# A decoder on one core: the state-space scan's products and sums move from GpSimd to VectorE and TensorE, a probability copy moves to ScalarE, and the order of all stages is written out

## The chip, the cores and the metric

The kernel runs on one core of a Trainium2 chip. The metric is the device time of one execution in microseconds, the median of several runs. A core has TensorE (PE, matrix products into PSUM banks), VectorE (DVE), ScalarE (ACT) and GpSimd (POOL), each with its own in-order queue of instructions, and SyncE (SP), which here issues DMAs. Engines wait for each other through semaphores.

## The reference

Four batches of 256 tokens, 256 features, two decoder layers, each sublayer followed by a residual add and a layer norm:

```
x = LN(x + attn0(x))          # attention over the 4 batch entries, per token
x = LN(x + ssm(ctx, z=x))     # selective scan over 256 positions, 16 states
x = LN(x + moe0(x))           # top 2 of 8 small experts
x = LN(x + attn1(x))          # causal attention, 16 heads, rotary positions
x = LN(x + xattn(x, ctx))     # cross-attention, 16 heads of 128
x = LN(x + moe1(x))           # top 1 of 8 experts with capacity, plus a shared one
```

The scan, for each batch, each of 256 channels and each of 16 states n, is

```
state_t = state_(t-1) * exp(delta_t * A_n) + (delta_t * u_t) * B_n,t
y_t     = sum over n of state_n,t * C_n,t ;  y = (y + D*u) * silu(z)
```

## The kernel before

All is fp32. Channels or tokens lie on the 128 partitions. Work is cut into stages, each for one batch b: ssm_front (input projection, convolution, delta), attn0, ssm (the scan), moe0, attn1, xattn, and fold once (products of weights that make cross-attention cheaper). Every engine's program has one generator for each stage; each `yield` ends a step. `run_layers` advances the generators in one common order of steps, the same on all engines, so the order of a stage's step fixes its place in each engine's queue. Before, that order came from `PLAN`, which gives each stage a begin and a length; steps are spread evenly and sorted.

The scan stage handles one state n after the other as a 128x512 tile (two channel halves of 256 positions). Rows B_n and C_n come by DMA, broadcast to all partitions, into a ring of four buffers `bc_all` (SP's `load_bc`; a buffer is refilled once the output product that read it is done). Per state:

- ScalarE: `decay` = exp(delta * A_n), two instructions (L1295)
- input product `drive` = du * B_n: VectorE for batch 0 (L916), GpSimd for batches 1 to 3 (L1496)
- VectorE: the scan itself (L926), into one of three `state` buffers
- output product `state` *= C_n: VectorE for even n (L935), GpSimd for odd n (L1503)
- sum into `y_sum`: GpSimd, 15 per batch (L1515)

`decay` and `drive` have two buffers. A scan waits until the sum of three states earlier has read its buffer. After the 16 states VectorE adds D*u (L943), multiplies by silu(z) (L947), TensorE transposes y (L483) and VectorE normalizes (L809 is the last step of each norm; GpSimd supplies the root, L1464).

Cross-attention runs one head per two steps in a software pipeline: TensorE makes queries (L686), scores (L671), transposes of the probabilities (L680), values (L662) and output (L653), through three PSUM banks `x_psum` in rotation; the accumulator has a bank of its own, `o_psum`. VectorE masks and reduces the scores (L1100), takes reciprocals (L1091) and copies the transposed probabilities out of PSUM (L1109). ScalarE drains queries and values (the helper L1216), takes exponentials (L1398) and scales the probabilities (L1405).

L1033 masks keys by head in attn1, L874 and L892 multiply in attn0, L854 and L857 to L859 are of ssm_front. L456 is attn0's projection, L591 attn1's scores, L633 and L634 the fold.

Of the kernel before, what the change touches and what calls it, by code (L numbers as in the profile page):

```python
# [28 lines left out]
P = 128  # L29
# [21 lines left out]
def last():  # L51

    return _LAST[-1]
# [67 lines left out]
class Engine:  # L121
# [15 lines left out]
PLAN = (  # L137
    ("ssm_front", 0, 0, 33),
    ("attn0", 0, 0, 48),
    ("ssm_front", 1, 33, 22),  # L140
    ("ssm", 0, 37, 49),
    ("attn0", 1, 50, 33),
    ("ssm_front", 2, 55, 26),
    ("fold", 0, 86, 72),
    ("ssm_front", 3, 89, 18),
    ("attn0", 2, 91, 39),
    ("moe0", 0, 92, 15),
    ("ssm", 1, 94, 88),
    ("attn1", 0, 105, 61),
    ("attn0", 3, 130, 33),  # L150
    ("xattn", 0, 168, 112),
    ("moe0", 1, 182, 41),
    ("ssm", 2, 182, 95),
    ("attn1", 1, 222, 57),
    ("ssm", 3, 281, 100),
    ("moe0", 2, 284, 46),
    ("xattn", 1, 286, 103),
    ("attn1", 2, 334, 47),
    ("moe0", 3, 385, 32),
    ("xattn", 2, 389, 117),  # L160
    ("attn1", 3, 417, 62),
    ("xattn", 3, 533, 86),
)


def run_layers(**stages):


    running = [stages[name](b) for name, b, _, _ in PLAN]
    steps = sorted((begin + (n + 0.5) * length / STEPS[name], i)  # L170
                   for i, (name, _, begin, length) in enumerate(PLAN) for n in range(STEPS[name]))
    for _, i in steps:
        next(running[i])
    assert all(next(stage, None) is None for stage in running)


def decoder(nc, a, out):
    ctx = ExitStack()
    with ctx:
# [55 lines left out]
        def arena(name, words):  # L235
# [126 lines left out]
            bc_stored0 bc_stored1 bc_stored2 bc_stored3 ld_mask ld_ctx drive_ready seen_even seen_odd y_added  # L362
# [14 lines left out]

        def seen(k):

            return sg["seen_odd" if k % 2 else "seen_even"].nth(k // 2)  # L380

        def added(k):

            return sg["y_added"].nth(k // DS * (DS - 1) + max(k % DS - 1, 0))
# [18 lines left out]
        def _(eng):  # L403
# [375 lines left out]
        def _(eng):  # L779
# [124 lines left out]
            def ssm(b):  # L904
# [3 lines left out]
                scanned = {}  # L908
                driven = {}
                for i in range(DS + 2):  # L910
                    if i < DS and not b:

                        v.wait_ge(*bc_here(i))
                        if i >= NB:
                            v.wait_ge(*scanned[i - NB])
                        V.tensor_tensor(drive[:, i % NB, :, :], du[:, :, b, :],  # L916
                                        bc_all[:, i % NBC, 0, :].unsqueeze(1).broadcast_to([P, 2, S]),
                                        ALU.mult).then_inc(*sg["dve_step"].inc())
                        driven[i] = last()
                    if 1 <= i <= DS:  # L920
                        k = b * DS + i - 1
                        v.wait_ge(*sg["decay_ready"].nth(2 * k + 1))
                        v.wait_ge(*(sg["drive_ready"].nth(k - DS) if b else driven[k]))
# [6 lines left out]
                        scanned[k] = last()  # L930
                    if i >= 2 and not i % 2:
                        k = b * DS + i - 2
                        v.wait_ge(*bc_here(k))
                        v.wait_ge(*scanned[k])
                        V.tensor_tensor(state[:, k % NSTATE, :, :], state[:, k % NSTATE, :, :],  # L935
                                        bc_all[:, k % NBC, 1, :].unsqueeze(1).broadcast_to([P, 2, S]),
                                        ALU.mult).then_inc(*sg["seen_even"].inc())
                    yield
                yield

                v.wait_ge(*sg["y_added"].nth((b + 1) * (DS - 1) - 1))
                for et in range(2):
                    V.scalar_tensor_tensor(y_sum[:, et, :], u[:, et, b, :], ssm_p[:, et, 6:7], y_sum[:, et, :],  # L943
                                           ALU.mult, ALU.add).then_inc(*sg["dve_step"].inc())
# [134 lines left out]
            def xattn(b):  # L1079
# [6 lines left out]
                for i in range(XH + 5):  # L1086
# [124 lines left out]
        def _(eng):  # L1211
# [167 lines left out]
            def xattn(b):  # L1379
                drain(xx_feat[:, :, :], "x4t", b, ring=x_psum)  # L1380
                yield
                for i in range(XH + 5):
# [5 lines left out]
                    yield  # L1388
                    if i < XH:
# [10 lines left out]
                    if 2 <= i < XH + 2:  # L1400
                        h = i - 2
                        j = h % NX
                        act.wait_ge(*sg["xinv_ready"].nth(b * XH + h))
                        for qt in range(2):
                            A(px[:, j, qt, :], px[:, j, qt, :], ACT.Copy,  # L1405
                              scale=x_inv[:, j, qt:qt + 1]).then_inc(*sg["pn_ready"].inc())
# [42 lines left out]
        def _(eng):  # L1449
# [37 lines left out]
            def ssm(b):  # L1487

                pool.wait_ge(*sg["delta_ready"].nth(b))
                for n in range(DS + 3):  # L1490
                    k = b * DS + n
                    if n < DS and b:
                        pool.wait_ge(*bc_here(k))
                        if k >= NB:
# [3 lines left out]
                                        ALU.mult).then_inc(*sg["drive_ready"].inc())  # L1498
                    if n >= 3 and n % 2 and n < DS + 2:
                        j = k - 2  # L1500
                        pool.wait_ge(*bc_here(j))
                        pool.wait_ge(*sg["decay_used"].nth(j))
                        G.tensor_tensor(state[:, j % NSTATE, :, :], state[:, j % NSTATE, :, :],  # L1503
                                        bc_all[:, j % NBC, 1, :].unsqueeze(1).broadcast_to([P, 2, S]),
                                        ALU.mult).then_inc(*sg["seen_odd"].inc())
                    if n >= 4:
                        k -= 3
                        pool.wait_ge(*seen(k))
                        if n == 4:
                            pool.wait_ge(*seen(k - 1))  # L1510
                        if b and n == 4:
                            pool.wait_ge(*psum.full("yt", b - 1))
                        if n > 4:
                            pool.wait_ge(*sg["y_added"].nth(b * (DS - 1) + n - 5))
                        G.tensor_tensor(y_sum[:, :, :],  # L1515
                                        state[:, (k - 1) % NSTATE, :, :] if n == 4 else y_sum[:, :, :],
                                        state[:, k % NSTATE, :, :], ALU.add).then_inc(*sg["y_added"].inc())
# [223 lines left out]
```

## Time and profile before

| | us |
|---|---|
| median of 3 runs (785.33 to 786.75) | 785.64 |
| the profiled execution | 789.05 |
| its span, first to last instruction | 787.0 |
| PE busy | 607.9 (77%) |
| PE weight loads busy | 438.5 (56%) |
| DVE busy | 511.5 (65%) |
| ACT busy | 381.0 (48%) |
| POOL busy | 247.6 (31%) |
| mean granted TensorE clock | 0.873 of full speed |

PE's busy time comes from pipelined matrix products whose ends are modelled. An fp32 matrix product shows as two records. Weight loads (PEld) overlap the products. Records of one engine can overlap by some hundredths of a microsecond.

### The profile page before, as it was taken

To read this page: it belongs to the slowest core of one execution; us is meant where nothing else is said; L and a number is where in the kernel's file an instruction comes from. 1 tells how busy PE (TensorE), PEld (TensorE's weight loads), DVE (VectorE), ACT (ScalarE), POOL (GpSimd) and SP (SyncE) were. 2 spreads that over 40 slices of the span, in tenths; PEclk is the share of its full clock that TensorE was granted. 3 is DMA by queue.
4 is the path that set the end of the run, shared out by engine and by line. 5 is a ranking of instruction groups with operands and counts; after the bars stand their busy time and mean duration, and the time that the engine had idled before them with its cause. 6 is when DMAs were issued, how large, how long until landed. Compare 5 with 4: busy or idle time off the path is not lost.

```text
span 787.0 us, 8901 instructions
## 1 busy us (share of the span) xinstructions
PE 607.9 (77%) x2900; PEld 438.5 (56%) x2900; DVE 511.5 (65%) x1125; ACT 381.0 (48%) x1024; POOL 247.6 (31%) x194
## 2 busy tenths in 40 slices
PE   4555336666665988898688999799999899997980
PEld 2333123344344766566466666657777688753980
DVE  1699998889897799765978783746434443331315
ACT  1663435235632756685374588245774466430120
POOL 0036461537573387520586430100000000012005
PEclk9767657588875899999789999999999999998995
DMA  8722210312113121110122000000001600043013
GB/s 310 271 70 53 56 53 3 81 40 41 35 19 87 28 61 47 40 42 1 27 59 49 27 1 1 1 1 0 1 1 57 278 1 1 15 174 100 14 41 107
DMA packets 27453, 45.15 MB, mean 57 GB/s; under 512 B 4200, under 2 KB 24448, under 8 KB 26496
## 3 DMA queue, kind: packets, MB, share of 16 engines
q1 hardware_dynamic: 26064, 41.34, 17.4%
q0 software_dynamic: 768, 2.10, 0.9%
q10 hardware_dynamic: 576, 1.15, 0.4%
q8 instruction: 23, 0.38, 0.2%
q14 instruction: 22, 0.18, 0.1%
HBM read 41.30 MB, written 4.33 MB: 58 GB/s over the span
## 4 chain that ended last, share of the span: by engine, by line
PE 46%; DVE 27%; issue 10%; ACT 6%; POOL 5%; DMA 5%; SPq 0%; POOLq 0%; DVEq 0%; ACTq 0%
PE x_psum L686 6%; PE x_psum L671 5%; DVE state L926 5%; PE x_psum L662 5%; PE o_psum L653 5%; PE psum L591 3%; PE psum L766 3%; PE x_psum L680 3%; DVE arena_one L1033 2%; PE x_psum L715 2%; DVE state L935 2%; DVE x_tok L809 2%; DMA bc_all<-bc_dram 2%; ACT arena_two L1398 2%; PE psum L420 2%
## 5 line engine op out<-in xcount | busy, mean ns | idle before, releaser
L1216 ACT ACTIVATE arena_two<-x_psum 128x256 f32<-128x256 f32 x160 | 58.9, 383 | 114.4 <-PE x_psum L686 89.6
L1464 POOL TENSOR_TENSOR ln_rs<-ln_var,half_neg 128x2 f32<-128x2 f32 x24 | 19.5, 813 | 282.2 <-DVE ln_var L800 282.1
L926 DVE TENSOR_TENSOR_SCAN state<-decay,drive 128x512 f32<-128x512 f32 x64 | 93.4, 1460 | 4.0 <-POOL y_sum L1515 3.1
L1496 POOL TENSOR_TENSOR drive<-du,bc_all 128x512 f32<-128x512 f32 x48 | 67.7, 1414 | 81.8 <-DVE state L926 79.6
L1515 POOL TENSOR_TENSOR y_sum<-y_sum,state 128x512 f32<-128x512 f32 x56 | 86.3, 1541 | 1.3
L662 PE MATMUL x_psum<-arena_two 128*128 128x256 f32 x256 | 69.2, 393 | 11.3 <-DVE arena_two L1109 10.9
L686 PE MATMUL x_psum<-xx_feat,arena_two 128*128 128x256 f32 x256 | 73.4, 413 | 5.3 <-ACT xx_feat L1216 3.5
L671 PE MATMUL x_psum<-ctx_t,arena_two 128*128 128x256 f32 x256 | 72.0, 406 | 5.6 <-ACT arena_two L1216 5.5
L1398 ACT ACTIVATE arena_two<-arena_two 128x256 f32<-128x256 f32 x128 | 63.6, 501 | 22.2 <-DVE arena_two L1100 22.1
L1100 DVE CUSTOM_DVE_ANT_0 arena_two<-x_psum,arena_two 128x256 f32<-128x256 f32 x128 | 48.9, 418 | 34.2 <-PE x_psum L671 33.6
L1295 ACT ACTIVATE decay<-delta,a_neg 128x255 f32<-128x255 f32 x128 | 57.3, 500 | 23.2 <-DVE state L926 23.2
L653 PE MATMUL o_psum<-arena_two 128*128 128x256 f32 x256 | 67.0, 384 | 1.8 <-ACT arena_two L1216 1.6
L662 PEld LDWEIGHTS x_psum<-arena_two 128*128 128x128 f32 x256 | 47.4, 192 | 25.2 <-DVE arena_two L1109 19.1
L1503 POOL TENSOR_TENSOR state<-state,bc_all 128x512 f32<-128x512 f32 x32 | 48.6, 1519 | 37.8 <-DVE state L926 37.8
L671 PEld LDWEIGHTS x_psum<-ctx_t,arena_two 128*128 128x128 f32 x256 | 48.9, 200 | 19.5 <-ACT arena_two L1216 9.6
L1405 ACT ACTIVATE arena_two<-arena_two 128x256 f32<-128x256 f32 x128 | 57.4, 498 | 0.0
L686 PEld LDWEIGHTS x_psum<-xx_feat,arena_two 128*128 128x128 f32 x256 | 49.0, 209 | 12.7 <-ACT xx_feat L1216 4.3
L653 PEld LDWEIGHTS o_psum<-arena_two 128*128 128x128 f32 x256 | 46.5, 190 | 13.7 <-issue 5.3
L1109 DVE COPY arena_two<-x_psum 128x512 f32<-128x512 f32 x64 | 43.9, 685 | 13.8 <-PE x_psum L680 13.8
L1216 ACT ACTIVATE arena_one<-psum 128x512 f32<-128x512 f32 (+1 forms) x80 | 41.3, 550 | 22.4 <-PE psum L429 14.0
L680 PE MATMUL x_psum<-ident,arena_two 128*128 128x128 f32 x256 | 40.2, 281 | 6.8 <-ACT arena_two L1405 6.7
L591 PE MATMUL psum<-arena_one 128*128 128x512 f32 x64 | 35.4, 648 | 11.8 <-ACT arena_one L1345 10.4
(217 smaller groups left out, 1129.1 us busy)
## 6 DMA issues: line engine op xcount, KB each, us to landing
bc_all<-bc_dram SPq DMA_DIRECT2D x64, 256.0 KB, 4.5
arena_one<-in_w SPq DMA_DIRECT2D x2, 2816.0 KB, 14.6
arena_two<-in_w SPq DMA_DIRECT2D x1, 3072.0 KB, 10.6
arena_two<-in_wx_q SPq DMA_DIRECT2D x1, 2048.0 KB, 10.3
arena_two<-in_wx_o SPq DMA_DIRECT2D x1, 2048.0 KB, 16.8
arena_one<-in_x_t SPq DMA_DIRECT2D x1, 1024.0 KB, 6.3
x_tok<-in_x SPq DMA_DIRECT2D x1, 1024.0 KB, 8.3
delta<-xd_dram SPq DMA_DIRECT2D x1, 1024.0 KB, 5.3
```

What stands on the lines that cost most here:

```text
L591: mm(ps[:, :], q_feat[:, g // 2, P:S], k_head[:, g % 2, 2 * i:2 * i + 2, :], start=True, stop=False)
L653: ins = mm(acc[:, qt * D:(qt + 1) * D], ox_feat[:, h % 2, qt * P:(qt + 1) * P], m_o[:, h, :], start=(h == 0 and qt == 0), stop=(h == XH - ...
L662: ins = mm(ps[:, 0:S], ctx_tok[:, 2 * b + kt, :], px_t[:, h % 2, kt, :], start=(kt == 0), stop=(kt == 1))
L671: ins = mm(ps[:, qt * S:(qt + 1) * S], qx_feat[:, h % 2, qt * P:(qt + 1) * P], ctx_t[:, b * S:(b + 1) * S], start=True, stop=True)
L680: ins = tr(ps[:, kt * S + qt * P:kt * S + (qt + 1) * P], px[:, h % NX, qt, kt * P:(kt + 1) * P], ident[:, :])
L686: ins = mm(ps[:, 0:S], m_q[:, i, k, :], xx_feat[:, k, :], start=(k == 0), stop=(k == KD - 1))
L926: V.tensor_tensor_scan(state[:, k % NSTATE, :, :].rearrange("p e s -> p (e s)"), decay[:, k % NB, :, :].rearrange("p e s -> p (e s)"), dri ...
L1216: return A(dst, src, ACT.Copy).then_inc(*(signal or sg["act_step"]).inc())
L1398: A(px[:, j, qt, :], px[:, j, qt, :], ACT.Exp, bias=x_nmax[:, j, qt:qt + 1], scale=-1.0, accum_out=x_sum[:, j, qt:qt + 1]).then_inc(*sg["s ...
L1405: A(px[:, j, qt, :], px[:, j, qt, :], ACT.Copy, scale=x_inv[:, j, qt:qt + 1]).then_inc(*sg["pn_ready"].inc())
L1496: G.tensor_tensor(drive[:, k % NB, :, :], du[:, :, b, :], bc_all[:, k % NBC, 0, :].unsqueeze(1).broadcast_to([P, 2, S]), ALU.mult).then_in ...
L1515: G.tensor_tensor(y_sum[:, :, :], state[:, (k - 1) % NSTATE, :, :] if n == 4 else y_sum[:, :, :], state[:, k % NSTATE, :, :], ALU.add).the ...
```

## The change

Each batch's scan now names an engine for each of three jobs: `DRIVE` and `SEEN` (input and output products) are VectorE for all batches, `ADD` (the sum) is TensorE for batch 0 and VectorE for batches 1 to 3. TensorE's sum is a product with the identity that accumulates in the `o_psum` bank; VectorE then reads y from there. GpSimd keeps, of the scan, the product `du` and the roots. The copy of transposed probabilities moves from VectorE to ScalarE, and ScalarE's scaling of the probabilities stands ahead of the query drain and the exponentials in a step. `PLAN` is replaced by `ORDER`, a list of stage, batch and number of steps, read from first to last. Cut to its core (the wait conditions that only rename semaphores are left out):

```diff
-PLAN = (
-    ("ssm_front", 0, 0, 33),
-    ("attn0", 0, 0, 48),
...
-    ("xattn", 3, 533, 86),
-)
+ORDER = """
+    ssm_front 0 7, ssm_front 1 1, attn0 0 5, ssm_front 1 1, attn0 0 3, fold 0 2, ssm_front 1 1, ssm 0 3,
+    attn0 1 1, fold 0 1, ssm 0 2, attn0 1 1, fold 0 1, ssm 0 2, fold 0 2, ssm 0 2, ssm_front 1 1, ssm 0 1,
+    attn0 1 1, ssm 0 2, ssm_front 1 1, ssm 0 2, attn0 1 1, ssm 0 1, attn0 1 1, ssm 0 1, attn0 1 1, ssm 0 2,
+    ssm_front 1 1, ssm 0 2, ssm_front 1 1, ssm_front 2 2, ssm 0 2, attn0 1 1, ssm_front 2 2, attn0 1 1,
+    ssm 0 1, ssm 1 2, moe0 0 1, ssm_front 2 1, ssm 1 2, ssm_front 2 2, moe0 0 1, ssm 1 1, attn0 2 1,
...
+    attn0 2 1, ssm 1 1, attn1 0 1, ssm 1 1, moe0 1 1, attn0 3 2, moe0 1 1, attn1 0 1, moe0 1 2, attn0 3 1,
+    attn1 0 1, moe0 1 3, fold 0 1, moe0 1 1, attn1 0 3, attn0 3 1, moe0 1 2, attn1 0 1, attn0 3 2,
+    attn1 0 1, attn0 3 1, attn1 0 1, moe0 1 1, attn0 3 1, fold 0 1, attn1 0 2, attn1 1 2, xattn 0 3,
+    attn1 1 1, xattn 0 2, ssm 2 1, attn1 1 1, xattn 0 2, attn1 1 2, xattn 0 2, ssm 2 1, attn1 1 1,
...
+    xattn 0 1, ssm 3 1, xattn 0 1, moe0 2 1, xattn 0 3, xattn 1 4, moe0 2 1, xattn 1 1, moe0 2 1,
...
+    attn1 2 1, moe0 3 1, xattn 1 2, moe0 3 1, attn1 2 1, moe0 3 1, xattn 1 4, moe0 3 3, xattn 1 1,
+    moe0 3 3, xattn 1 2, xattn 2 1, moe0 3 1, xattn 2 5, moe0 3 1, xattn 2 2, attn1 3 1, xattn 2 1,
...
+    attn1 3 1, xattn 2 1, attn1 3 1, xattn 2 3, attn1 3 1, xattn 2 6, attn1 3 1, xattn 2 2, xattn 3 44
+"""
+NAMES = {"D": "dve", "P": "pool", "T": "pe"}
+DRIVE = "DDDD"
+SEEN = "DDDD"
+ADD = "TDDD"

 # TensorE, ssm(b)
-                for _ in range(DS + 5):
+                for i in range(DS + 5):
+                    if ADD[b] == "T" and 3 <= i < DS + 3:
+                        n = i - 3
+                        if n == 0:
+                            pe.wait_ge(*loaded("ld_const"))
+                        pe.wait_ge(*seen(b * DS + n))
+                        mm(o_psum.banks[0][:, :], ident[:, :], state[:, (b * DS + n) % NSTATE, :, :].rearrange("p e s -> p (e s)"),
+                           start=(n == 0), stop=(n == DS - 1)).then_inc(*sg["y_added_pe"].inc())
                     yield

 # VectorE, ssm(b)
+                for i in range(DS + 3):
+                    if i >= 4 and ADD[b] == "D":
+                        k = b * DS + i - 3
...
+                        V.tensor_tensor(y_sum[:, :, :],
+                                        state[:, (k - 1) % NSTATE, :, :] if i == 4 else y_sum[:, :, :],
+                                        state[:, k % NSTATE, :, :], ALU.add).then_inc(*sg["y_added_dve"].inc())
+                    if i < DS and DRIVE[b] == "D":
...
                     if 1 <= i <= DS:
...
+                    if 2 <= i < DS + 2 and SEEN[b] == "D":
...

 # VectorE, xattn(b)
-                    if 3 <= i < XH + 3:
-                        h = i - 3
-                        ps = x_psum.get(v, "pxt", b, h)
-                        if h >= 2:
-                            v.wait_ge(*x_psum.full("pvx", b, h - 2))
-                        V.tensor_copy(px_t[:, h % 2, :, :].rearrange("p a b -> p (a b)"),
-                                      ps[:, :]).then_inc(*x_psum.drain("pxt", b, h).inc())

 # ScalarE, xattn(b)
+                    if 2 <= i < XH + 2:
...
+                            A(px[:, j, qt, :], px[:, j, qt, :], ACT.Copy,
+                              scale=x_inv[:, j, qt:qt + 1]).then_inc(*sg["pn_ready"].inc())
+                    if 3 <= i < XH + 3:
+                        h = i - 3
+                        if h >= 2:
+                            act.wait_ge(*x_psum.full("pvx", b, h - 2))
+                        drain(px_t[:, h % 2, :, :], "pxt", b, h, ring=x_psum)
                     if i < XH:
```

## Rows read from the trace of the kernel before

**Rows 1.** Stretches: length, busy time (and count) by engine, PE clock, DMA share, GB/s.

```profile
38.00:118.00 80.00, 39.12 (x93) 21.80 (x94) 76.15 (x98) 35.66 (x69) 42.36 (x28) 0.67 0.23 59
118.00:244.00 126.00, 77.95 (x353) 49.48 (x353) 112.43 (x166) 55.62 (x138) 65.04 (x47) 0.74 0.19 44
244.00:379.00 135.00, 118.65 (x574) 88.44 (x575) 101.36 (x228) 82.06 (x227) 61.14 (x46) 0.90 0.15 35
379.00:507.00 128.00, 109.85 (x552) 80.45 (x550) 94.23 (x224) 75.60 (x219) 55.64 (x41) 0.94 0.11 25
507.00:615.00 108.00, 102.94 (x534) 75.88 (x535) 52.07 (x173) 61.16 (x184) 1.38 (x2) 0.98 0.08 30
615.00:684.00 69.00, 65.61 (x330) 54.74 (x329) 27.06 (x104) 39.56 (x129) 0.69 (x1) 1.00 0.12 51
```

The engines in it are PE, PEld, DVE, ACT and POOL, in this order.

**Rows 2.** Timeline of VectorE: start, duration, instruction, count.

```profile
114.18 0.73 DVE L809 TENSOR_SCALAR x_tok<-ln_r,ln_mv,ln_rs 128x256 f32<-128x256 f32 x2
...
118.31 2.62 DVE L809 TENSOR_SCALAR x_tok<-ln_r,ln_mv,ln_rs 128x256 f32<-128x256 f32 x2 [0.80 <-POOL ln_rs L1464]
...
135.63 1.20 DVE L926 TENSOR_TENSOR_SCAN state<-decay,drive 128x512 f32<-128x512 f32 x1
136.76 0.39 DVE L854 TENSOR_SCALAR arena_one<-arena_one 128x512 f32<-128x512 f32 x1
...
138.65 0.69 DVE L858 TENSOR_TENSOR arena_one<-du,arena_one 128x512 f32<-128x512 f32 x1
...
171.41 0.66 DVE L935 TENSOR_TENSOR state<-state,bc_all 128x512 f32<-128x512 f32 x1
...
191.54 1.13 DVE L1033 TENSOR_SCALAR arena_one<-arena_one,head_of 128x256 f32<-128x256 f32 x4
```

**Rows 3.** Timeline of GpSimd in the same stretch.

```profile
118.24 2.54 POOL L1496 TENSOR_TENSOR drive<-du,bc_all 128x512 f32<-128x512 f32 x2
```

**Rows 4.** VectorE's groups from 38 to 244: busy, mean ns, idle before.

```profile
L926 DVE TENSOR_TENSOR_SCAN state<-decay,drive 128x512 f32<-128x512 f32 x32 | 48.9, 1531 | 1.5 <-POOL y_sum L1515 1.3
...
L935 DVE TENSOR_TENSOR state<-state,bc_all 128x512 f32<-128x512 f32 x16 | 13.7, 857 | 0.0
L809 DVE TENSOR_SCALAR x_tok<-ln_r,ln_mv,ln_rs 128x256 f32<-128x256 f32 x14 | 12.3, 921 | 2.4 <-POOL ln_rs L1464 2.4
L1033 DVE TENSOR_SCALAR arena_one<-arena_one,head_of 128x256 f32<-128x256 f32 x16 | 11.9, 811 | 0.0
L892 DVE TENSOR_TENSOR arena_two<-arena_two 128x512 f32<-128x512 f32 (+2 forms) x6 | 10.7, 1781 | 0.1
L874 DVE TENSOR_TENSOR arena_two<-arena_two 128x512 f32<-128x512 f32 (+2 forms) x6 | 8.1, 1356 | 0.1
```

**Rows 5.** Groups of the whole span, by shape.

```profile
L1515 POOL TENSOR_TENSOR y_sum<-y_sum,state 128x512 f32<-128x512 f32 x56 | 86.3, 1541 | 1.3
L1496 POOL TENSOR_TENSOR drive<-du,bc_all 128x512 f32<-128x512 f32 x48 | 67.7, 1414 | 81.8 <-DVE state L926 79.6 <-DMA bc_all<-bc_dram 2.2
...
L1109 DVE COPY arena_two<-x_psum 128x512 f32<-128x512 f32 x64 | 43.9, 685 | 13.8 <-PE x_psum L680 13.8
...
L1216 ACT ACTIVATE arena_one<-psum 128x512 f32<-128x512 f32 x60 | 34.2, 605 | 20.3 <-PE psum L429 14.0 <-PE psum L412 6.3
```

**Rows 6.** TensorE's groups: three of the whole span, L456 from 38 to 118.

```profile
L591 PE MATMUL psum<-arena_one 128*128 128x512 f32 x64 | 35.4, 648 | 11.8 <-ACT arena_one L1345 10.4 <-ACT arena_one L1216 1.4
...
L633 PE MATMUL x_psum<-arena_two 128*128 128x128 f32 x64 | 12.3, 324 | 0.0
...
L634 PE MATMUL x_psum<-arena_two 128*128 128x256 f32 x32 | 11.5, 448 | 0.0
...
L456 PE MATMUL psum<-arena_one 128*128 128x512 f32 (+1 forms) x48 | 23.4, 651 | 6.4 <-ACT arena_two L1216 6.4
```

**Rows 7.** The chain of waits: start, duration, what.

```profile
24.27 8.35 DMA bc_dram<-arena_one
...
45.02 4.51 DMA bc_all<-bc_dram
```

More of the change, by code:

```diff
@@ L134 @@
 STEPS = {"ssm_front": 7, "attn0": 8, "ssm": DS + 7, "fold": 8, "moe0": 11, "attn1": 21, "xattn": 2 * (XH + 5) + 2}
-PLAN = (
-    ("ssm_front", 0, 0, 33),
-    ("attn0", 0, 0, 48),
[L140 to L161, printed above, removed]
-    ("xattn", 3, 533, 86),
-)
@@ L177, in decoder @@
+"""
[3 more added lines that the diff above has]
+ADD = "TDDD"
+def run_layers(**stages):
+    running = {}
+    for entry in ORDER.split(","):
+        name, b, steps = entry.split()
+        if (name, b) not in running:
+            running[name, b] = stages[name](int(b))
+        for _ in range(int(steps)):
+            next(running[name, b])
+    assert all(next(stage, None) is None for stage in running.values())
 def decoder(nc, a, out):
@@ L907, in ssm @@
                 v.wait_ge(*sg["decay_clear"].nth(0))
[L908 to L919, printed above, removed]
+                y = o_psum.banks[0][:, :].rearrange("p (e s) -> p e s", e=2) if ADD[b] == "T" else y_sum
+                for i in range(DS + 3):
+                    k = b * DS + i
+                    if i >= 4 and ADD[b] == "D":
+                        k = b * DS + i - 3
+                        v.wait_ge(*seen(k))
+                        if i == 4:
+                            v.wait_ge(*seen(k - 1))
+                            if b:
+                                v.wait_ge(*psum.full("yt", b - 1))
+                        else:
+                            v.wait_ge(*added(k - 1))
+                        V.tensor_tensor(y_sum[:, :, :],
+                                        state[:, (k - 1) % NSTATE, :, :] if i == 4 else y_sum[:, :, :],
+                                        state[:, k % NSTATE, :, :], ALU.add).then_inc(*sg["y_added_dve"].inc())
+                    if i < DS and DRIVE[b] == "D":
+                        k = b * DS + i
+                        v.wait_ge(*bc_here(k))
+                        if k >= NB:
+                            v.wait_ge(*sg["decay_used"].nth(k - NB))
+                        V.tensor_tensor(drive[:, k % NB, :, :], du[:, :, b, :],
+                                        bc_all[:, k % NBC, 0, :].unsqueeze(1).broadcast_to([P, 2, S]),
+                                        ALU.mult).then_inc(*sg["driven_dve"].inc())
                     if 1 <= i <= DS:
@@ L1489, in ssm @@
                 pool.wait_ge(*sg["delta_ready"].nth(b))
-                for n in range(DS + 3):
-                    k = b * DS + n
-                    if n < DS and b:
+                for i in range(DS + 3):
+                    k = b * DS + i
+                    if i < DS and DRIVE[b] == "P":
                         pool.wait_ge(*bc_here(k))
@@ L1497, in ssm @@
                                         bc_all[:, k % NBC, 0, :].unsqueeze(1).broadcast_to([P, 2, S]),
[L1498 to L1505, printed above, removed]
@@ L1508, in ssm @@
+                    if i >= 4 and ADD[b] == "P":
+                        k = b * DS + i - 3
                         pool.wait_ge(*seen(k))
-                        if n == 4:
+                        if i == 4:
                             pool.wait_ge(*seen(k - 1))
[L1511 to L1514, printed above, removed]
+                            if b:
+                                pool.wait_ge(*psum.full("yt", b - 1))
+                        else:
+                            pool.wait_ge(*added(k - 1))
```

77 lines of the change are left out of this document (49 added, 28 removed).

## The prediction

> **What bounds the kernel now.** I read the stretches first, because the average shares of the page (PE 77%, VectorE 65%) belong to no stretch in particular. [rows 1] cut the span at the milestones of the pipeline: 38 us is the first scan product, 118 the end of batch 0's scan stage, and from 244, 379, 507 and 615 the four cross-attention batches run one after another. The reader should see two regimes. From 38 to 244 VectorE is busy 76.15 + 112.43 = 188.6 of 206 us (91.6%), PE about half of it, and PE's granted clock is 0.67 and 0.74: VectorE sets the pace. From 244 to 684 PE has it: 118.65 of 135, 109.85 of 128, 102.94 of 108, 65.61 of 69, at a clock of 0.90 to 1.00. The last 103 us (routing and the experts) are outside the change. So the change pays only through VectorE's work ahead of 244, and through PE's idle time behind it, 16.35 + 18.15 + 5.1 + 3.4 us.
>
> Then the timeline of VectorE, for what its time consists of. The same instruction has two durations: a pair of L809 took 0.73 us at 114.18 and 2.62 at 118.31 [rows 2]. In the slow case POOL was inside two 128x512 tensor_tensor (118.24 to 120.78) [rows 3], in the fast one it was not. A scan with POOL quiet takes 1.20 us [rows 2]; its mean from 38 to 244 is 1.531 [rows 4]. VectorE's 91.6% is thus partly POOL's doing.
>
> **The change part by part.**
>
> *What VectorE loses and gains, over the run.* It takes over 48 input products that POOL ran at 1.414 us, the 32 odd output products, and 45 of the 60 sums that POOL ran at about 1.54 [rows 5]. Their price on VectorE is not in the trace for the sum; the nearest row is an add of two 128x512 SBUF tiles, 0.69 (L858 at 138.65) [rows 2], and I use it for input products and sums; the slow mean of L935, 0.857, bounds them above [rows 4], and the 0.39 of a one-tensor operation (L854) below [rows 2]. Products and sums: 48 x 0.69 + 32 x 0.66 + 45 x 0.69 = 85 us more. The copy of transposed probabilities, 43.9 us [rows 5], leaves. POOL keeps only one product per batch and the tiny roots.
>
> *VectorE from 38 to 244.* Relief when POOL falls quiet, from [rows 4] less the quiet prices of [rows 2]: 32 scans x (1.531 - 1.20) = 10.6; 16 L935 x (0.857 - 0.66) = 3.2; 14 L809 x (0.921 - 0.365) = 7.8; 16 L1033 x (0.811 - 1.13/4) = 8.4; L892 and L874, priced quiet as 0.69 x 768/512 = 1.03, 4.5 + 2.0. Sum 36.5. Added in that stretch: batch 1's 16 input products (11.0), the odd products of batches 0 and 1 (16 x 0.66 = 10.6), batch 1's 15 sums (10.4): 32. The order also pulls moe0 of batch 1 and the first two steps of attn1 of batch 1 ahead of cross-attention 0, because attn1's transpose stands before it in PE's queue. On PE I count 8 records of 512 columns (5.2 at L591's 0.648 [rows 6]), and 20 of 256 columns at half of it (6.5): 12 us; on VectorE I take the same 12, an estimate. So 188.6 - 36.5 + 32 + 12 = 196 us. At the old 91.6% that lasts 214 us: cross-attention 0 would start at 252, eight later than now. Bounds: 95% busy gives 244, 88% gives 261.
>
> *Batch 0's sums on PE.* 16 products with the identity, each 128x512 in fp32, so two records of 0.648 [rows 6]: 20.7 us. They stand in PE's queue in order, each waiting for VectorE's output product, and what is queued behind one (projections of attn0, the fold) waits too; VectorE's scan waits for the sum three products back. From 38 to 118 PE is busy 39.12 of 80 [rows 1]; with the sums and the half of the fold that the order places there (half of 12.3 + 11.5 [rows 6]), 71.7. It fits, barely. I charge 3 us, bounds 0 and 17 (worked out under the slower rival). The start of batch 0's scans can't come earlier: the store of its rows waits 8.35 us, to 32.62, behind the weights in one DMA queue [rows 7]. Nor can a step be shorter than the ring of four row buffers lets it: a refill takes 4.51 us [rows 7] and must fit into about one step plus what lies around it. The new scan step without fillers (0.69 + 1.20 + 0.66 = 2.55) is below that, so batch 0's stretch doesn't shrink by the relief; I therefore leave 91.6% rather than raise it. Cross-attention 0 at 255.
>
> *The copy on ScalarE.* 64 at about 0.605 [rows 5], 9.7 us per batch. In [rows 1] ScalarE is busy 82 of 135, 76 of 128, 61 of 108, 40 of 69; with 9.7 more no stretch comes above 75%, and the drain stands before the next query drain and the exponentials, one step earlier than PE needs the result. Cost nothing, PE being the cover; if ScalarE were late by the length of the drain every time, 16 x 0.6 = 10 us in the last batch, which runs alone. A gain is excluded there, since PE is already at 95%.
>
> *Cross-attention 0 to 3.* PE's work stays except for what was moved. Batch 0: 118.65 - 12 = 106.7. Batch 1: moe0 of batch 3 now stands in it, about 5 of PE by the same counting: 115. Batch 2: 98. Batch 3: 69 whole. The idle time: VectorE's slow keys, scans and norms end, but each scan step now has four operations, 3.25 us, ahead of the score reductions. VectorE's load is 101.36 of 135 and 94.23 of 128 now [rows 1]; by the prices above it gains 16 x (0.69 + 0.69) + 8 x 0.66 = 27 and loses 11 of copies and about as much relief. So the load hardly moves, its pieces get shorter. I take 12 us idle for batch 0, 11 for batch 1, 5 for batch 2: 118.7 + 126 + 103 + 69 = 416.7 against 440.
>
> A busy PE row may hide room. LDWEIGHTS are busy 88.44 of 135, 80.45 of 128, 75.88 of 108 but 54.74 of 69 in the last batch [rows 1]: 66, 63, 70 and 79%. "Perfetto Trace Analysis" of the Trainium skill, section Identifying the Most-Contended Engine, says that matmul busy time misjudges the distance to the limit, since matmuls are pipelined, and that the weight loads' share should be used instead. The rows agree as far as a share of 79% is reached here at all; what it would do is the second rival.
>
> Sum: 255 + 416.7 = 671.7 against 684, 12.3 us less. The profiled execution took 789.05 us, 2.05 outside its span of 787.0, so 776.7 on its own; the median of the runs lies 3.4 lower, at 785.64, and I carry the difference over: 773.
>
> **The rivals.**
>
> *The idle time goes.* If POOL's delays cause it, batches 0 and 1 fall to batch 2's 5 us and the sums on PE cost nothing: 252 + 111.7 + 120 + 103 + 69 = 655.7, or 757 us. For it: the slow instructions of [rows 2, 4] sit in chains that PE waits for. Against: in-order queues wait on each other for other reasons as well.
>
> *PE has far more room.* If all batches reach the last one's weight-load share of 79%, they take 111.5 + 101.5 + 95.7 + 69 = 378: 252 + 378 = 630, or 732 us. Against it: attn1 has 512-column matmuls, with less loading per column [rows 6].
>
> *Nothing is gained.* Idle time stays as now: 123 + 133 + 103 + 69 = 428, from 255: 683, or 785.
>
> *Slower: VectorE's scan step blocks the scores.* Per head a step grows from a scan, half a product and a copy (2.2 us) to 3.25, so by 1.0 us. Where PE waits for the score reduction behind it a third of the time, 32 heads cost 11 us on top of the idle time as now: 439 from 255, 694, so 796 us. It decides from the point where VectorE's busy share in batches 0 and 1 passes some 90% and PE's idle time is ended by the reduction. A milder neighbour: batch 0's sums stick behind PE's projections. Three such blocks take 23.4 us [rows 6], 7.8 each, with a fold step of 3 behind two of them, against 5.1 us of two scan steps: up to 17 us. Then 269 + 416.7 = 685.7, or 787.
>
> **How the numbers follow.** Forecast 46% (763 to 783), idle time gone 20%, far more room 6%, nothing 7%, slower 21%. About 0.2%, 1.6 us, is what a measurement here can tell from no change. So faster 0.72, same 0.07, slower 0.21. The range reaches through the first rival and its neighbourhood (745) and to the slower rival (798); it leaves out most of the 6% below and some of the slower cases above.
>
> **What would show it.** VectorE's scans, keys and norms should all stand at their quiet durations, 1.20, 0.28 and 0.37 us, and POOL under 40 us busy. Cross-attention 0 should start at 250 to 260, later than 244, and its batches 0 and 1 end in under 120 and 128 us. The sums on PE should show no scan that waits for them above 3 us. The prediction is wrong if the start comes later than 265, if added products cost more than 0.75, if batch 3 alone exceeds 72 us (ScalarE's drain on the path), or if PE's idle time in batches 0 and 1 is ended mostly by VectorE's reductions.

## The result: 727.10 us, and where the time went

The changed kernel takes 727.10 us (median, 726.68 to 727.21) against 786.19 for the kernel before beside it: a ratio of 0.9242, 95% interval 0.9220 to 0.9265. The prediction said faster, 773, with 745 as its lower end: the direction was right and the size was not. The profiled execution spans 725.3 us.

The stretches of the kernel after, cut at its own milestones (end of batch 0's scan stage, start of cross-attention 0, residual adds that end its four batches). Columns as in [rows 1]: length, busy time and count of PE, weight loads, VectorE, ScalarE and GpSimd, PE clock, DMA share, GB/s.

```profile
38.00:114.00 76.00, 56.06 (x182) 29.77 (x181) 59.94 (x102) 40.02 (x90) 3.34 (x4) 0.88 0.29 60
114.00:249.00 135.00, 77.24 (x341) 47.49 (x341) 124.89 (x253) 56.77 (x124) 8.03 (x10) 0.71 0.18 42
249.00:342.00 93.00, 90.71 (x508) 71.00 (x506) 82.87 (x199) 83.72 (x234) 1.38 (x2) 1.00 0.23 49
342.00:452.00 110.00, 106.01 (x568) 80.08 (x568) 95.41 (x261) 85.12 (x238) 2.76 (x4) 1.00 0.14 30
452.00:555.00 103.00, 100.77 (x528) 76.58 (x528) 40.34 (x147) 70.37 (x200) 2.07 (x3) 0.97 0.01 2
555.00:624.00 69.00, 66.03 (x333) 55.73 (x333) 18.44 (x91) 51.23 (x147) 0.69 (x1) 1.00 0.23 94
```

[rows 1] cut the kernel before elsewhere: at the first query product of each batch, which for batches 1 and 2 comes 5 us behind the residual add of the batch before. Cut at the residual adds, its four batches read:

```profile
244.00:373.00 129.00, 113.48 (x556) 84.12 (x556) 96.34 (x219) 80.30 (x224) 57.95 (x43) 0.92 0.15 37
373.00:502.00 129.00, 112.45 (x552) 82.69 (x552) 95.70 (x219) 75.99 (x219) 58.14 (x43) 0.92 0.11 25
502.00:613.00 111.00, 104.19 (x544) 77.00 (x544) 54.17 (x183) 61.93 (x186) 2.06 (x3) 0.98 0.06 22
613.00:683.00 70.00, 65.93 (x328) 54.69 (x327) 27.75 (x104) 39.79 (x129) 0.69 (x1) 1.00 0.15 62
```

Cross-attention 0 starts 5 us later (249 for 244), with more stages ahead of it. Then it needs 93 us instead of 129, the next batches 110 for 129 and 103 for 111, the last one 69 for 70. PE idles 2.3, 4.0, 2.2 and 3.0 us in the four, where it idled 15.5, 16.6, 6.8 and 4.1. And PE's clock is 1.00 in the first two, where it was 0.92.

VectorE ahead of cross-attention, the groups that answer to [rows 4]:

```profile
L968 DVE TENSOR_TENSOR_SCAN state<-decay,drive 128x512 f32<-128x512 f32 x32 | 38.9, 1216 | 2.9 <-ACT decay L1330 2.9
L959 DVE TENSOR_TENSOR drive<-du,bc_all 128x512 f32<-128x512 f32 x32 | 21.8, 687 | 10.5 <-DMA bc_all<-bc_dram 8.9 <-DVE delta L879 0.6 <-DVE state L968 0.5
L976 DVE TENSOR_TENSOR state<-state,bc_all 128x512 f32<-128x512 f32 x32 | 21.2, 666 | 0.0
L950 DVE TENSOR_TENSOR y_sum<-y_sum,state 128x512 f32<-128x512 f32 x14 | 9.6, 688 | 0.3
...
L839 DVE TENSOR_SCALAR x_tok<-ln_r,ln_mv,ln_rs 128x256 f32<-128x256 f32 x18 | 6.6, 409 | 2.3 <-POOL ln_rs L1504 2.1
```

The scan's mean is 1.216 us (1.531 before), a norm's last step 0.409 (0.921). The row buffers' refills show as 8.9 us in front of the input product.

What PE waits for from the start of cross-attention 0 to the end of 1, first before, then after: total us, times, longest.

```profile
PE x_psum L662 <- DVE arena_two L1109: 10.3, 7, 3.0
PE psum L412 <- DVE x_tok L809: 5.8, 3, 2.7
PE x_psum L680 <- ACT arena_two L1405: 4.8, 1, 4.8
```

```profile
PE x_psum L716 <- ACT xx_feat L1251: 1.5, 2, 0.8
PE x_psum L701 <- ACT arena_two L1251: 1.4, 3, 0.5
```

### The profile page after: what moved, and what is told of

It reads as the page before. It is cut to its first block, busy times and chain, and to the rows that moved or that the text cites. A ratio compares the mean times of both kernels' runs of the same rounds, so it can differ in the third digit from the quotient of the medians.

```text
span 725.3 us, 8895 instructions
## 1 busy us (share of the span) xinstructions
PE 590.6 (81%) x2932; PEld 429.0 (59%) x2932; DVE 470.4 (65%) x1186; ACT 419.6 (58%) x1089; POOL 39.8 (5%) x54
## 4 chain that ended last, share of the span: by engine, by line
PE 53%; DVE 14%; ACT 5%; issue 3%; DMA 2%; POOL 2%; POOLq 0%; DVEq 0%; ACTq 0%
PE x_psum L692 7%; PE o_psum L683 7%; PE x_psum L701 7%; PE x_psum L716 7%; PE x_psum L710 3%; PE psum L796 3%; PE psum L621 2%; PE x_psum L745 2%; PE psum L443 2%; PE psum L803 1%; DVE state L968 1%; PE psum L615 1%; ACT arena_two L1251 1%; PE psum L604 1%; PE psum L435 1%
## 5 line engine op out<-in xcount | busy, mean ns | idle before, releaser
L1251 ACT ACTIVATE arena_two<-x_psum 128x256 f32<-128x256 f32 (+1 forms) x224 | 95.7, 446 | 59.2 <-PE x_psum L692 24.7
L968 DVE TENSOR_TENSOR_SCAN state<-decay,drive 128x512 f32<-128x512 f32 x64 | 77.8, 1216 | 2.9 <-ACT decay L1330 2.9
L1142 DVE CUSTOM_DVE_ANT_0 arena_two<-x_psum,arena_two 128x256 f32<-128x256 f32 x128 | 48.9, 420 | 39.4 <-PE x_psum L701 38.7
L701 PE MATMUL x_psum<-ctx_t,arena_two 128*128 128x256 f32 x256 | 68.5, 390 | 3.8 <-ACT arena_two L1251 3.8
L716 PE MATMUL x_psum<-xx_feat,arena_two 128*128 128x256 f32 x256 | 67.9, 389 | 2.2 <-ACT xx_feat L1251 2.2
L692 PE MATMUL x_psum<-arena_two 128*128 128x256 f32 x256 | 66.5, 382 | 0.8 <-ACT arena_two L1251 0.6
L959 DVE TENSOR_TENSOR drive<-du,bc_all 128x512 f32<-128x512 f32 x64 | 43.7, 685 | 10.9 <-DMA bc_all<-bc_dram 9.2
L716 PEld LDWEIGHTS x_psum<-xx_feat,arena_two 128*128 128x128 f32 x256 | 45.1, 194 | 8.3 <-ACT xx_feat L1251 2.9
L1133 DVE RECIPROCAL arena_two<-arena_two 128x2 f32<-128x2 f32 x64 | 10.3, 161 | 50.1 <-ACT arena_two L1445 49.9
L976 DVE TENSOR_TENSOR state<-state,bc_all 128x512 f32<-128x512 f32 x64 | 42.5, 666 | 0.0
L710 PEld LDWEIGHTS x_psum<-ident,arena_two 128*128 128x128 f32 x256 | 32.1, 141 | 6.4
## 6 DMA issues: line engine op xcount, KB each, us to landing
arena_two<-in_w SPq DMA_DIRECT2D x1, 3072.0 KB, 10.6
```

The costliest lines, as they stand in the source:

```text
L692: ins = mm(ps[:, 0:S], ctx_tok[:, 2 * b + kt, :], px_t[:, h % 2, kt, :], start=(kt == 0), stop=(kt == 1))
L701: ins = mm(ps[:, qt * S:(qt + 1) * S], qx_feat[:, h % 2, qt * P:(qt + 1) * P], ctx_t[:, b * S:(b + 1) * S], start=True, stop=True)
L710: ins = tr(ps[:, kt * S + qt * P:kt * S + (qt + 1) * P], px[:, h % NX, qt, kt * P:(kt + 1) * P], ident[:, :])
L716: ins = mm(ps[:, 0:S], m_q[:, i, k, :], xx_feat[:, k, :], start=(k == 0), stop=(k == KD - 1))
L968: V.tensor_tensor_scan(state[:, k % NSTATE, :, :].rearrange("p e s -> p (e s)"), decay[:, k % NB, :, :].rearrange("p e s -> p (e s)"), dri ...
L1142: V.tensor_tensor_reduce(px[:, j, qt, :], ps[:, qt * S:(qt + 1) * S], mask_add[:, b, :], -XSCALE, 3e38, ALU.add, ALU.min, x_nmax[:, j, qt: ...
```

## The experiments

The change has three parts: **engines** (products and sums off GpSimd), **copy** (transposed probabilities by ScalarE) and **order**. Six runs complete all eight combinations; the others cut the order in two and load or relieve one engine. The part copy always takes the earlier place of ScalarE's scaling with it; no run parts these two. Ratios are to runs of the kernel before on the same chip, with 95% intervals. "Start" is PE's first query product of cross-attention 0 (L686, L716 after), each batch's length runs from there, or from the residual add of the batch before, to its own residual add (L1115, L1150 after); all from the traces.

| kernel | engines, copy, order | us | ratio | start | xattn 0, 1, 2, 3 |
|---|---|---|---|---|---|
| before | - - - | 786 | 1 | 244 | 129, 129, 112, 70 |
| e5_only_copy | - copy - | 776.70 | 0.9877 (0.9830 to 0.9923) | 243 | 128, 124, 107, 68 |
| e6_only_engines | engines - - | 771.37 | 0.9818 (0.9782 to 0.9854) | 233 | 128, 124, 111, 70 |
| e2_only_order | - - order | 761.70 | 0.9685 (0.9642 to 0.9728) | 265 | 99, 119, 104, 70 |
| e1_old_order | engines copy - | 759.86 | 0.9650 (0.9606 to 0.9693) | 235 | 121, 124, 109, 68 |
| e4_order_copy | - copy order | 748.67 | 0.9516 (0.9471 to 0.9561) | 266 | 93, 114, 103, 68 |
| e3_copy_back | engines - order | 745.21 | 0.9476 (0.9433 to 0.9519) | 248 | 99, 117, 104, 70 |
| after | engines copy order | 727.10 | 0.9242 (0.9220 to 0.9265) | 249 | 93, 111, 103, 68 |
| e12_new_head | engines copy, order up to the start | 756.98 | 0.9624 (0.9581 to 0.9667) | 247 | 107, 122, 107, 68 |
| e13_old_head | engines copy, order from the start | 748.23 | 0.9498 (0.9459 to 0.9538) | 271 | 93, 111, 100, 68 |
| e7_pool_noise | after + GpSimd load | 789.99 | 1.0049 (1.0019 to 1.0079) | 288 | 104, 124, 100, 68 |
| e9_pool_late | GpSimd again in batches 2, 3 | 730.25 | 0.9282 (0.9247 to 0.9316) | 248 | 94, 114, 103, 68 |
| e8_sum_vector | batch 0's sums on VectorE | 730.89 | 0.9292 (0.9248 to 0.9337) | 252 | 92, 111, 103, 68 |
| e10_sum_pe_two | batch 1's sums on PE too | 731.53 | 0.9295 (0.9263 to 0.9327) | 253 | 92, 110, 103, 68 |
| e14_small_old | e12, short scans in 2, 3 | 735.69 | 0.9354 (0.9272 to 0.9437) | 249 | 98, 111, 107, 68 |
| e15_small_new | after, short scans in 2, 3 | 721.30 | 0.9171 (0.9075 to 0.9268) | 248 | 92, 109, 100, 68 |

### The three parts

**e1_old_order** puts the old list back:

```diff
-ORDER = """ ...
+PLAN = (("ssm_front", 0, 0, 33), ("attn0", 0, 0, 48),
...
```

> The changed kernel with the old order of steps (the list of begins and lengths), engines and copy as changed. Theory A (GpSimd's quiet is the gain: VectorE's instructions fall to their quiet durations whatever the order): most of the 59 us stay, 735 to 750 us, PE's granted clock above 0.95 from the start of cross-attention 0 on. Theory B (the written-out order is the gain): 770 to 786 us, PE idle in cross-attention 0 and 1 as before, above 12 us each. My bet is A, 745.

760, between the two theories and nearer neither: 26 of 59 us stay without the order. VectorE's scans are quiet (mean 1.23 us), and still cross-attention 0 and 1 take 121 and 124, the second at a clock of 0.90 where theory A wanted more than 0.95. So quiet alone isn't the gain there.

```profile
234.00:355.00 121.00, 106.30 (x556) 79.08 (x556) 94.39 (x244) 87.75 (x240) 2.85 (x4) 0.98 0.17 40
355.00:479.00 124.00, 113.39 (x554) 83.64 (x552) 93.18 (x243) 84.99 (x235) 2.85 (x4) 0.90 0.13 26
```

**e2_only_order**: the kernel before with `ORDER` in place of `PLAN`.

> The kernel before with nothing changed but the order of steps, written out as in the change; products and sums stay on GpSimd, the copy on VectorE. Theory A: 770 to 790 us, scans still at a mean near 1.46 us. Theory B: 730 to 755 us.

762, better than A allows and worse than B. Over all 64 scans the mean grows from 1.46 to 1.56 us, the start moves out by 21 us to 265, and yet cross-attention 0 shrinks from 129 to 99. The order works without a quiet GpSimd.

**e3_copy_back**:

```diff
 # VectorE, xattn
+                        V.tensor_copy(px_t[:, h % 2, :, :]..., ps[:, :]).then_inc(*x_psum.drain("pxt", b, h).inc())
 # ScalarE, xattn
-                        drain(px_t[:, h % 2, :, :], "pxt", b, h, ring=x_psum)
...                      # and ScalarE's scaling goes back to the end of its step
```

> The changed kernel with the copy of transposed probabilities back on VectorE, and ScalarE's scaling back at the end of the step. Theory A: VectorE gets 11 us per batch where it is busy 83 of 93 and 95 of 110 us, so batches 0 and 1 stretch by 3 to 8 us each: 733 to 743 us. Theory C (the copy was the stall: before, PE's longest named wait in cross-attention was for that copy, 10.3 us in two batches): 740 to 755 us, with PE waiting for the copy again. If neither, 727.

745, theory C's range: 18 us worse than the changed kernel (ratio 0.9476 against 0.9242), nearly 7 in each of the first two batches. Its stretches of cross-attention 0 and 1:

```profile
248.00:347.00 99.00, 92.51 (x504) 70.92 (x505) 91.40 (x214) 75.23 (x218) 1.38 (x2) 1.00 0.20 46
347.00:465.00 118.00, 109.55 (x574) 79.97 (x572) 105.85 (x278) 78.67 (x223) 2.76 (x4) 1.00 0.12 28
```

VectorE is busy 92 and 90% of them, ScalarE 76 and 67%. With the copy on ScalarE it is 89 and 87%, and 90 and 77%. PE's waits are small and spread in both, so C's one stall isn't shown. That VectorE, near its limit, delays PE a little everywhere is the reading left; no run isolates it from the place of ScalarE's scaling.

**e4_order_copy**: e2 with the copy on ScalarE.

> The kernel before with the new order and the copy on ScalarE, products and sums still on GpSimd. Theory A: 760 to 780 us, only the copy's share gained. Theory B with C: 728 to 745 us, as the changed kernel nearly.

749. Cross-attention takes 93, 114, 103, 68, as in the changed kernel within 4 us, with GpSimd busy as ever. What the engines add to this is mostly the start, 249 instead of 266.

**e6_only_engines** and **e5_only_copy** are the single parts on the old order.

> The kernel before with the scan's products and sums moved off GpSimd as in the change; old order, copy on VectorE. From the runs so far: all but the copy of the change gave 745, all but the order 760. If the parts add up: 786 - (762 - 745) = 769 us. If the new order is needed for the engines to pay: 778 to 786 us.

> The kernel before with only the copy moved to ScalarE (and the scaling moved ahead in ScalarE's step). If the parts add up: 786 - (762 - 749) = 773 us. If the copy's 10 us of named waits in cross-attention 0 and 1 are replaced by waits for the score reductions, which stand behind the same scans: 780 to 787 us.

771 and 777: close to what was expected if the parts add up (769, 773). Against the runs of before beside each, single parts give 24 (order), 16 (engines) and 10 us (copy), 50 together; all three give 59. Some 9 us come only from the combination, and with intervals of 3 or 4 us to either side for each part that size is rough. e5 has the mechanism of its second expectation, though not the time: PE's longest named wait in cross-attention 0 and 1 is no longer for the copy on VectorE but for the score reductions there:

```profile
PE x_psum L662 <- DVE arena_two L1100: 9.5, 6, 2.8
```

### What in the order

**e12_new_head** and **e13_old_head** join two lists at the first step of cross-attention 0:

```diff
 ORDER = """
     ...              # e12: the new steps up to here; e13: the old ones
-    xattn 0 3, ...   # e12: from here the remaining steps in the old order
+    ...              # e13: in the new order
```

> The changed kernel; up to the first step of cross-attention 0 the new order, all remaining steps in the old order. Theory D (the new order gains in cross-attention because moe0 of batch 1, the end of batch 1's scan stage and the beginning of attn1 of batch 1 are out of its way): the start stays near 249, cross-attention 0 takes 93 to 100 us, 1 to 3 as with the old order (124, 109, 68): 737 to 748 us. Theory E (what counts is how the steps are dealt out inside cross-attention): cross-attention 0 takes 110 to 121, in all 755 to 770 us.

> The changed kernel; the old order up to the first step of cross-attention 0, all remaining steps in the new relative order. Theory D: the start falls to 234 as with the old order, cross-attention 0 takes 115 to 121 us since moe0 of batch 1 lies in it again, 1 to 3 as changed (111, 103, 68): 735 to 745 us. Theory E: cross-attention 0 takes 100 to 107: 718 to 730 us, which could beat the changed kernel.

Theory D falls. From e1 to e12 the start moves out by 13 us (234.5 to 247.4) and cross-attention 0 shrinks by 14.5 (121.0 to 106.5): work moved ahead is paid at one end and gained at the other. From e12 to the changed kernel everything ahead is the same, and batches 0, 1, 2 fall from 107, 122, 107 to 93, 111, 103, the whole from 757 to 727: E, 30 us. E's total for e12 holds (755 to 770); cross-attention 0, at 106.5, lies between the two theories' ranges. e13 has the short batches too, but not E's time, nor D's: its start is 271. The new dealing presupposes the steps that the new head has done, so e13's list puts them, all of batch 1's moe0 among them, in front of the start. It therefore tests the dealing, not D.

Both dealings have about one scan step to two steps of cross-attention. They differ in which of the two the scan step precedes. VectorE's steps of cross-attention alternate between a reciprocal and the score reductions. In the new list 20 of the 24 scan-stage steps inside cross-attention 0 stand directly ahead of a reciprocal, behind the reductions, and 4 directly ahead of the reductions; in e12's list 10 and 13. For cross-attention 1 it is 13 and 9, against 9 and 13. From the end of a head's scores to the start of its reductions the traces have, summed over the 16 heads of batches 0 and 1, 19.8 and 25.0 us in e12 and 4.7 and 12.6 in the changed kernel.

What PE meets in the old dealing, e12. First VectorE's timeline from 268 to 272, then PE's: start, duration, instruction, and in brackets the idle time before it and what ended it.

```profile
268.45 0.69 DVE L958 TENSOR_TENSOR y_sum<-y_sum,state 128x512 f32<-128x512 f32 x1
269.06 0.68 DVE L967 TENSOR_TENSOR drive<-du,bc_all 128x512 f32<-128x512 f32 x1
269.66 1.22 DVE L976 TENSOR_TENSOR_SCAN state<-decay,drive 128x512 f32<-128x512 f32 x1
270.80 0.66 DVE L984 TENSOR_TENSOR state<-state,bc_all 128x512 f32<-128x512 f32 x1
271.38 0.42 DVE L1150 CUSTOM_DVE_ANT_0 arena_two<-x_psum,arena_two 128x256 f32<-128x256 f32 x1
...
271.72 0.42 DVE L1150 CUSTOM_DVE_ANT_0 arena_two<-x_psum,arena_two 128x256 f32<-128x256 f32 x1
```

```profile
267.83 0.38 PE L709 MATMUL x_psum<-ctx_t,arena_two 128*128 128x256 f32 x1
268.05 0.60 PE L718 MATMUL x_psum<-ident,arena_two 128*128 128x128 f32 x4
268.49 1.04 PE L724 MATMUL x_psum<-xx_feat,arena_two 128*128 128x256 f32 x4
269.36 1.03 PE L691 MATMUL o_psum<-arena_two 128*128 128x256 f32 x4
272.29 1.10 PE L700 MATMUL x_psum<-arena_two 128*128 128x256 f32 x4 [1.90 <-DVE arena_two L1150]
```

One whole scan step, 2.9 us, stands ahead of the score reductions, while the scores (L709), ready since 268.2, hold the PSUM bank that PE's value product (L700) needs. Over cross-attention 0 and 1 this is PE's longest named wait in e12:

```profile
PE x_psum L700 <- DVE arena_two L1150: 10.2, 11, 2.4
```

In the changed kernel no instruction of PE is on record as waiting for the reductions (L1142 there).

**e14_small_old** and **e15_small_new** take the length out of VectorE's scan steps, not the waits. In batches 2 and 3 each of these instructions covers 32 of 512 columns and the rest isn't computed, so the times serve for comparison alone:

```diff
+                w = 16 if b >= 2 else S
-                        V.tensor_tensor_scan(state[:, k % NSTATE, :, :].rearrange("p e s -> p (e s)"),
+                        V.tensor_tensor_scan(state[:, k % NSTATE, :, :].rearrange("p e s -> p (e s)")[:, 0:2 * w],
...                      # likewise the input product, the output product and the sum
```

> The kernel with the new head and the old dealing of steps inside cross-attention (757 us), with VectorE's four scan instructions of batches 2 and 3 cut to 16 of 256 positions: all waits and the number of instructions stay, their length goes (the rest of these batches' scan isn't computed). Theory F (the old dealing loses because score reductions wait behind scan steps in VectorE's queue): cross-attention 0 falls from 106 to 93 to 97 us, 1 from 122 to 110 to 114, PE's gaps there from 25 us to below 8: about 732 to 740 us. Theory G (PE's queue itself is dealt out worse): they stay above 103 and 118: 748 to 757 us.

> The changed kernel with the same cut of VectorE's scan instructions in batches 2 and 3. Theory F and G: cross-attention 0 and 1 stay at 92 and 110 within 3 us, since PE is busy 97% there already: 722 to 728 us. If they fall by more than 5 us each, VectorE still holds PE up in the changed kernel.

Theory F holds for most of what happens in batches 0 and 1. Under the old dealing they fall from 106.5 and 122.3 to 97.7 and 110.6 (F: 93 to 97 and 110 to 114); the named wait above is gone from the list, and scores wait 3.2 and 3.0 us for their reductions instead of 19.8 and 25.0. Under the new dealing they fall by 0.7 and 1.3 only, though VectorE loses as much work, so its load alone isn't the cause. Of the 26 us that the dealing is worth in these two batches, 20.5 less 2 thus hang on the length of the scan steps. Over the whole kernel it is half: the dealing is worth 30 us with full scans and still 14 with short ones (736 against 721): 6 in batch 0, 1 in batch 1, 7 in batch 2. Where PE idles 6.5 us of batch 0 in e14, it idles 1.5 in e15. In batch 2 the old dealing also leaves PE more to do, 550 records in e14 for 528 in e15. Theory G, PE's own queue, would cover this rest; nothing here isolates it.

The clock differs as well. e12's cross-attention 0 and 1, then e14's:

```profile
247.00:354.00 107.00, 93.11 (x505) 70.44 (x505) 81.79 (x198) 84.09 (x234) 1.47 (x2) 1.00 0.21 43
354.00:476.00 122.00, 110.33 (x551) 81.61 (x552) 92.54 (x241) 84.64 (x235) 2.85 (x4) 0.93 0.12 27
```

```profile
249.00:346.50 97.50, 90.99 (x505) 70.79 (x504) 43.68 (x197) 82.78 (x232) 1.47 (x2) 0.99 0.20 46
346.50:457.00 110.50, 105.99 (x553) 80.32 (x552) 55.29 (x241) 84.19 (x235) 2.85 (x4) 0.96 0.15 30
```

In batch 1 the same work keeps PE busy for 110.3 us at 0.93 and for 106.0 at 0.96. But waiting and a low clock do not go together stretch by stretch: e12's PE idles 14 us of batch 0 at a clock of 1.00, and 12 us of batch 1 at 0.93. What brings the clock down is not shown.

### GpSimd, and the sums on PE

**e7_pool_noise** leaves everything as changed and makes GpSimd work for nobody:

```diff
+                    if i < DS:
+                        pool.wait_ge(*driven(k))
+                        for _ in range(3):
+                            G.tensor_tensor(junk[:, :], junk[:, :], junk[:, :], ALU.mult).then_inc(*sg["pool_step"].inc())
+                            pool.wait_ge(*last())
```

> The changed kernel, with GpSimd made to multiply a scratch tile (128x384) by itself three times for each of the 64 states, as soon as the state's input product is there; nobody reads the result. Theory A in its full form: VectorE's instructions grow as before (scan mean 1.4 to 1.6 us); the start of cross-attention 0 goes from 249 to about 262 to 268, and cross-attention 0 and 1 grow by 5 to 10 us each: 750 to 765 us. Theory A for VectorE's stretch alone: the start moves as much, cross-attention stays within 3 us: 738 to 748 us.

790: the load alone undoes the change, with no data dependence on it. The load, then VectorE's groups ahead of the start and one of the whole span that reads PSUM:

```profile
L1537 POOL TENSOR_TENSOR junk<-junk 128x384 f32<-128x384 f32 x192 | 239.4, 1247 | 121.5 <-DVE drive L960 110.2
```

```profile
L969 DVE TENSOR_TENSOR_SCAN state<-decay,drive 128x512 f32<-128x512 f32 x32 | 47.7, 1491 | 3.2 <-ACT decay L1331 3.2
L977 DVE TENSOR_TENSOR state<-state,bc_all 128x512 f32<-128x512 f32 x32 | 38.1, 1192 | 0.0
...
L1143 DVE CUSTOM_DVE_ANT_0 arena_two<-x_psum,arena_two 128x256 f32<-128x256 f32 x128 | 48.7, 418 | 33.5 <-PE x_psum L702 33.3
```

Output products go from 0.666 to 1.192 us, scans from 1.216 to 1.491; the score reductions, whose scores come from PSUM, stay at 0.418 (0.420 quiet). The "GPSIMD Engine Reference" of the Trainium skill, section 8. Key points, says that the two engines share SBUF interfaces and contend where an instruction of VectorE has two SBUF inputs (or runs in a two-port mode). The trace agrees: products and scans have two such inputs, the reductions one. The start moves out by 39 us, cross-attention 0 and 1 grow by 12 and 13. The load (239 us) is about that of the scan's work before ([rows 5] and the odd products, some 203 us), but now all of the scan's work stands on VectorE to be slowed; that this makes it dearer than GpSimd's noise was before is argued, not shown.

**e9_pool_late**: `DRIVE = "DDPP"`, `ADD = "TDPP"`.

> The changed kernel with input products and sums of batches 2 and 3 back on GpSimd (their stages run beside cross-attention 0 and 1); batches 0 and 1 as changed. Theory A in its full form: cross-attention 0 and 1 stretch by 5 to 10 us each, 737 to 747 us. Theory A for VectorE's stretch alone: within 4 us of the changed kernel, 724 to 731 us.

730: GpSimd's real share in batches 2 and 3 costs 2 us in cross-attention 0 and 4 in 1. That is a net price, since the share relieves VectorE of work too; e7's load, which relieves nothing, cost 12 and 13 there. Quiet is worth most ahead of 249, where VectorE paces: 39 us in e7.

**e8_sum_vector** (`ADD = "DDDD"`) and **e10_sum_pe_two** (`ADD = "TTDD"`):

> The changed kernel with batch 0's sums on VectorE as in the other batches, instead of PE. If the sums on PE relieve VectorE: 15 x 0.69 = 10 us more for VectorE, of which the ring of row buffers hides part: 728 to 737 us. If PE's queue holds the scans up (the neighbour of my slower rival): 715 to 726 us.

> The changed kernel with batch 1's sums on PE as well. VectorE is busy 125 of the 135 us between the end of batch 0's scan stage and cross-attention 0, PE 77: 15 sums of 0.69 us leave VectorE, 16 identity products of about 1.4 us at the clock there come to PE. If VectorE paces this stretch: start of cross-attention 0 earlier by 5 to 10 us, 717 to 723 us. If its latencies (rings, in-order waits between PE and VectorE) pace it: 726 to 732 us.

731 and 732, the start at 252 and 253 for 249. Batch 0's sums on PE bring about 3 us rather than costing 3, at the edge of what the intervals tell apart. Batch 1's bring nothing: from 114 to the start VectorE is busy 116.6 of 139 us instead of 124.89 of 135, and waits take the place of the difference (in the changed kernel the first of these is 0.5 us, the others are not among its seven longest):

```profile
DVE delta L879 <- ACT arena_one L1284: 4.9, 1, 4.9
DVE arena_one L1093 <- PE psum L623: 3.3, 2, 2.4
DVE arena_one L1060 <- PE psum L569: 2.4, 1, 2.4
```

No run beat the changed kernel with the whole result computed.

## Why the prediction was wrong, point by point

- **VectorE's prices: right.** Added products at 0.687 and 0.666, sums at 0.688 (predicted 0.69, 0.66, 0.69), scans at 1.216; keys at 0.347 and norms at 0.409 somewhat above the 0.28 and 0.37. The start, forecast at 255 (250 to 260), is 249, later than before, as said. That is partly luck: VectorE has 185 us of work there, not 196, but is busy 88% of the 211 us, not 91.6%.
- **Sums on PE: a small gain, not 3 us of loss** (e8). The neighbour of the slower rival, sums stuck behind projections, didn't occur: PE's clock rose to 0.88 from 38 to 114, and the blocks of projections that weren't split took 5.4 and 5.3 us, not 7.8.
- **The copy "cost nothing, PE being the cover": wrong.** With the scaling's new place it is worth about 10 us alone and 18 on top of the rest. I asked whether ScalarE can bear it, not what VectorE's 11 us per batch are worth, above all where VectorE is itself close to its limit. Only for the last batch, which runs alone, did the forecast nearly hold (69.7 to 68.4 in e5).
- **PE's work in cross-attention 0 and 1: the step that failed.** I took 118.65 and 109.85 us of busy time for the work, subtracted 12 and added 5, and got 106.7 and 115. Cut at the first query products, as the sum was, it is 90.7 and 109.5:

```profile
342.00:456.00 114.00, 109.53 (x577) 81.67 (x578) 97.69 (x268) 85.40 (x238) 3.45 (x5) 0.99 0.14 29
```

Together with the idle time below this is 38 of the 49 us by which the sum was too long (671.7, and the span has 622.8 us up to the same point); 6 are the start, 5 the last two batches. There are two reasons for batch 0's 16 us. The busy row of before was partly at half clock: 0.90 over 135 us means a fifth of it, 27 us. Four products of L686 took 1.89 us there and 1.03 at full clock,

```profile
248.16 1.89 PE L686 MATMUL x_psum<-xx_feat,arena_two 128*128 128x256 f32 x4
...
260.84 1.03 PE L686 MATMUL x_psum<-xx_feat,arena_two 128*128 128x256 f32 x4
```

so about 12 of the 27 us were not work (an estimate from these rows). And more moved ahead than the 28 records counted: PE has 508 there, not 574. What moved shortens the stretch but not the whole (from e1 to e12 the start moves out by nearly as much); a higher clock shortens both.

- **PE's idle time, kept at 12 and 11 us: wrong.** In the same stretches it is 2.3 and 4.5. I treated the order as a list that moves a few stages and priced only what it carries past the start of cross-attention. How it deals the steps inside, with the scan steps mostly behind the score reductions instead of ahead of them, is 30 of the 59 us; about half of the 30 goes with the length of the scan steps (e14, e15), the rest is open.
- **The signs.** Of the signs named for being right, all came true, the start within 1.3 us and the durations within 0.07 us, and none of those for being wrong did. They tested VectorE and the start; none tested PE's work.
- **The rivals.** "Idle time goes" came true, but by another cause than it gave: not GpSimd's delays (with GpSimd quiet and the old order, e1's PE still idles 14.7 and 10.6 us) but the dealing (e12, e14). "VectorE's scan step blocks the scores" was a true mechanism with the sign turned round: it is what the old order suffers from (e5, e12), and the new one mostly avoids. "Far more room", given 6% and 732 us, comes nearest in the sum: 378 us for the four batches against 374 measured. That is luck: batch by batch it said 111.5, 101.5, 95.7 and 69 where 93, 111, 103 and 68 were measured, and the shares reached are 76, 73, 74 and 81%, not 79 throughout. What the Trainium skill says in "Perfetto Trace Analysis" (Identifying the Most-Contended Engine), that matmul busy time is no good measure of how near the limit is, agrees with the trace as far as the busy row of before hid a low clock. The page's own reason, that matmuls are pipelined, no run here tests.

## What to carry to other kernels

Before taking an engine's busy time for work, look at the granted clock beside it: at 0.90 a fifth of the stretch ran at the lower of the two clocks, and that part is shorter when the stretch comes to run at 1.00. With several engines near 90% in one stretch, price a change of order by which short instruction that another engine needs stands behind which long one, not only by what crosses a boundary. And 10 us taken from a nearly full engine are not hidden by the engine that sets the end. A sign that is meant to test a prediction must test its largest term.

## What the runs showed of the hardware that I had not expected

GpSimd's three scratch products per state (1.25 us each) slow VectorE's products on two SBUF tiles by 79% (0.666 to 1.192 us) but its scan by 23% (1.216 to 1.491). A scratch load that no one reads cost 63 us of 727 in this kernel.
